# A windowed attention stage of six layers: order of the work within a unit, order of q and k, and the weights' load in six transfers

## The diff under test

It leaves the arithmetic as it is and reorders the work within a unit. TensorE does scores, projection, turning instead of scores, turning, projection; the mask is put into the scores' bank first instead of last. ScalarE takes the heads out at the front of the next unit, the turned weights behind the exponent, and the second square last, behind the values; GELU's table is loaded in unit 5 behind the inverse norms instead of just ahead of GELU. VectorE does the scaling last, and the multiplication with the layer norm's gain goes from VectorE to GpSimd. q is projected, scaled and carried ahead of k. The next layer's qkv weights come in six transfers in units 2 to 7 of the row `b == 1` instead of one in unit 0, and w1's load goes from unit 0 to unit 1.

```diff
 NLP = 13
-K, Q = 0, 1
+K, Q = 1, 0
 KQ, V = 0, 1
...
+QKV_CUTS = 6
...
                   "sq_first sq_act log_act rn_act v_out exp_act pt_out o_out xs_hi_act fsq_act fln_act frs_act gelu_act "
-                  "max_dve sub_dve sum_dve rec_dve rot_second rot_dve scale_dve resid_dve fxc_dve fmul_dve xh_dve hh_dve fres_dve "
+                  "max_dve sub_dve sum_dve rec_dve rot_second rot_dve scale_dve resid_dve fxc_dve fmul_dve xh_pool hh_dve fres_dve "
                   "split_hi split sqadd rotadd norm_pool xs_lo_pool")
...
-            def load_qkv(layer):
-                sp.dma_start(wraw, wqkv[layer, :, :]).then_inc(wqkv_in, 16)
+            def load_qkv(layer, cut):
+                cols = slice(cut * (3 * INNER // QKV_CUTS), (cut + 1) * (3 * INNER // QKV_CUTS))
+                sp.dma_start(wraw[:, cols], wqkv[layer, :, cols]).then_inc(wqkv_in, 16)
...
                 layer, b = n // B, n % B
-                if b == 1 and u == 0 and layer + 1 < DEPTH:
+                if b == 1 and 8 - QKV_CUTS <= u and layer + 1 < DEPTH:
                     need(sp, p["split"], piece(layer, 3, V))
-                    load_qkv(layer + 1)
+                    load_qkv(layer + 1, u - 8 + QKV_CUTS)
                 if b == 0 and u == 2 and 0 < layer < DEPTH:
...
                     load_out(layer)
-                if b == 1 and u == 0 and 0 < layer < DEPTH:
+                if b == 1 and u == 1 and 0 < layer < DEPTH:
                     need(sp, p["fa_mm"], 3 * (n - 1))
...
             sp.dma_start(lp, lparams.rearrange("l p c -> p l c")).then_inc(lp_in, 16)
-            load_qkv(0)
+            for cut in range(QKV_CUTS):
+                load_qkv(0, cut)
             load_out(0)
...
                 n, g = pi // GROUPS, pi % GROUPS
-                if kind == K:
+                if kind == Q:
                     need(pe, p["split"], piece(n // B, g, KQ))
...
                 need(pe, p["sub_dve"], un)
+                first = un % UNITS % 2 == 0
+                pe.matmul(bank[5][:, :], identb[:, :], maskb[:, 0:512] if first else maskb[:, 512:1024],
+                          start=True, stop=False)
                 if hf == 0:
+                    need(pe, q_in, 128 * (pi + 1))
                     need(pe, k_in, 64 * (pi + 1))
-                    need(pe, q_in, 128 * (pi + 1))
-                first = un % UNITS % 2 == 0
                 for wl in range(UW):
...
                     for hd in range(GH):
-                        pe.matmul(bank[5][WIN * hd:WIN * hd + WIN, at_:at_ + 64],
-                                  qbd[:, pi % 2, hd // 2, hd % 2, t0:t0 + WIN],
-                                  kb[:, pi % 2, hd // 2, t0:t0 + 2 * WIN],
-                                  start=(wl == 0), stop=False)
-                pe.matmul(bank[5][:, :], identb[:, :], maskb[:, 0:512] if first else maskb[:, 512:1024],
-                          start=False, stop=True).then_inc(p["s_mm"], 1)
+                        mm = pe.matmul(bank[5][WIN * hd:WIN * hd + WIN, at_:at_ + 64],
+                                       qbd[:, pi % 2, hd // 2, hd % 2, t0:t0 + WIN],
+                                       kb[:, pi % 2, hd // 2, t0:t0 + 2 * WIN],
+                                       start=False, stop=(wl == UW - 1))
+                mm.then_inc(p["s_mm"], 1)
...
                     need(pe, w1_in, 16 * (m // B + 1))
-                    need(pe, p["xh_dve"], m + 1)
+                    need(pe, p["xh_pool"], m + 1)
                     need(pe, p["fres_dve"], m)
...
                     scores(un)
+                if 0 <= i < 2 * NG:
+                    project(i)
                 if 0 <= un - 1 < NU:
                     turn(un - 1)
-                if 0 <= i < 2 * NG:
-                    project(i)
                 if 0 <= i - 1 < 2 * NG:
...
             def gelu(m):
-                act.preload_act_table_set("gelu_and_others")
                 for j, (f0, fn) in enumerate(FT):
...
                                    bias=lp[0:fn, m // B, L_B1G + j:L_B1G + j + 1]).then_inc(p["gelu_act"], 1)
-                act.preload_act_table_set("natural_log_exp_and_others")
...
                     gelu(m)
+                    act.preload_act_table_set("natural_log_exp_and_others")
...
                 n, u, i, pi = un // UNITS, un % UNITS, un + 4, un // 2
+                if 0 <= un - 2 < NU:
+                    heads_out(un - 2)
                 row_work(n, u)
-                if 0 <= un - 1 < NU:
-                    turned_out(un - 1)
                 if 0 <= i < 2 * NG:
...
                     exponent(un)
+                if 0 <= un - 1 < NU:
+                    turned_out(un - 1)
                 if 0 <= i - 1 < 2 * NG:
                     rnorm(i - 1)
+                if 0 <= pi + 1 < NG:
+                    values_out(pi + 1, un % 2)
+                if u == 5 and 0 <= n - 1 < ROWS:
+                    act.preload_act_table_set("gelu_and_others")
                 if 0 <= i < 2 * NG:
                     square_second(i)
-                if 0 <= pi + 1 < NG:
-                    values_out(pi + 1, un % 2)
-                if 0 <= un - 1 < NU:
-                    heads_out(un - 1)
                 if u == 1 and 0 <= n + 1 < ROWS:
...
                 need(dve, p["fmean_mm"], m + 1)
+                need(dve, p["xh_pool"], m)
                 dve.tensor_tensor(fxc, xf, bank[7][:, :], ALU.subtract).then_inc(p["fxc_dve"], 1)
...
             def normed_row(m):
-                layer = m // B
                 need(dve, p["frs_act"], m + 1)
                 dve.tensor_tensor(fxc, fxc, frs, ALU.mult).then_inc(p["fmul_dve"], 1)
-                need(dve, p["fmul_dve"], m + 1)
-                need(dve, p["fa_mm"], 3 * m)
-                dve.tensor_scalar(xh, fxc, lp[:, layer, L_G:L_G + 1], lp[:, layer, L_B:L_B + 1], ALU.mult, ALU.add) \
-                   .then_inc(p["xh_dve"], 1)
...
                 m = n - 1
+                if u == 4 and 0 <= m < ROWS:
+                    normed_row(m)
                 if u == 4 and 0 <= m - 1 < ROWS:
...
                     residual(m)
-                if u == 4:
-                    normed_row(m)
                 if u == 6:
...
                     sums(un)
+                if 0 <= i < 2 * NG:
+                    rotation_first(i)
                 if 0 <= i - 1 < 2 * NG:
                     scale(i - 1)
-                if 0 <= i < 2 * NG:
-                    rotation_first(i)
                 row_work(n, u)
...
+            def gained_row(m):
+                layer = m // B
+                need(pool, p["fmul_dve"], m + 1)
+                need(pool, p["fa_mm"], 3 * m)
+                pool.tensor_scalar(xh, fxc, lp[:, layer, L_G:L_G + 1], lp[:, layer, L_B:L_B + 1], ALU.mult, ALU.add) \
+                    .then_inc(p["xh_pool"], 1)
...
-                need(pool, wqkv_in, 16 * (layer + 1))
+                need(pool, wqkv_in, 16 * QKV_CUTS * (layer + 1))
                 last = GROUPS * (B * layer - 1) + g
...
                     rotate(i)
+                if u == 4 and 0 <= n - 1 < ROWS:
+                    gained_row(n - 1)
                 next_weights(n, u)
```

## The program it belongs to

```python
DIM = 128; DEPTH = 6; HEADS = 16; DIM_HEAD = 64; WINDOW = 32
INNER = HEADS * DIM_HEAD; DIM_INNER = int(DIM * 4 * 2 / 3); QK_SCALE = 8.0
def attn_layer(x, Wqkv, qs, ksc, Wo):
    qkv = x @ Wqkv
    q, k, v = jnp.split(qkv, 3, -1)
    q, k, v = (sh(q), sh(k), sh(v))          # one (n, 64) matrix for each head
    q = l2norm(q) * qs
    k = l2norm(k) * ksc
    q = q * cos * scale + rotate_half(q) * sin * scale
    k = k * cos * inv + rotate_half(k) * sin * inv
    out = local_attention(q, k, v)           # windows of 32, each sees itself and the one before
    return out.transpose(0, 2, 1, 3).reshape(b, n, INNER) @ Wo
def local_attention(q, k, v):
    ...
    sim = jnp.einsum('bhwie,bhwje->bhwij', bq, bk2) * QK_SCALE
    sim = jnp.where(mask, -jnp.finfo(sim.dtype).max, sim)
    attn = jax.nn.softmax(sim, -1)
    out = jnp.einsum('bhwij,bhwje->bhwie', attn, bv2)
def ffn_layer(x, g, bln, W1, b1, W2, b2):
    mu = x.mean(-1, keepdims=True)
    var = ((x - mu) ** 2).mean(-1, keepdims=True)
    xn = (x - mu) / jnp.sqrt(var + 1e-05) * g + bln
    a, gate = jnp.split(xn @ W1 + b1, 2, -1)
    return a * jax.nn.gelu(gate, approximate=False) @ W2 + b2
for i in range(DEPTH):
    x = attn_layer(shift_tokens(x), Wqkv[i], q_scale[i], k_scale[i], Wo[i]) + x
    x = ffn_layer(shift_tokens(x), ln_g[i], ln_b[i], W1[i], b1[i], W2[i], b2[i]) + x
```

## Baseline

| | before |
|---|---|
| median of 3 runs | 2061.99 us (2055.36 to 2062.19) |
| profiled execution, its own time | 2059.06 us |
| its span | 2057.2 us |
| PE (matmul) busy | 1838.6 us, 89% |
| PEld (weight load) busy | 1238.7 us, 60% |
| DVE busy | 1598.7 us, 78% |
| ACT busy | 1344.9 us, 65% |
| POOL busy | 1235.1 us, 60% |
| PE busy from 500 to 1700 us | 1133.5 us |
| granted TensorE clock from 500 to 1700 us | 0.98 to 1.00 of full speed |

### Its profile

How to read it: one execution, slowest core, us unless ns; L and a number is a source line. 1 busy time by engine, 2 the same in 40 slices (tenths; PEclk the granted TensorE clock), 3 DMA queues, 4 the chain that set the end, 5 groups by cost and what they waited for, 6 DMA issues and landing times.

```text
span 2057.2 us, 59103 instructions
## 1 busy us (share of the span) xinstructions
PE 1838.6 (89%) x23984; PEld 1238.7 (60%) x24176; DVE 1598.7 (78%) x2353; ACT 1344.9 (65%) x2323; POOL 1235.1 (60%) x1085
## 2 busy tenths in 40 slices
PE   6176889999899999999999999989999999789997
PEld 2034666666666666666666666666666666426774
DVE  3745878888788887888878888878888888348997
ACT  4344777777677776777667767776777767464444
POOL 1764656775556865658755677556776665103764
PEclk9679999999999999999999999999999999999999
DMA  4002454444544445443453444444444444110000
GB/s 126 0 0 55 111 134 104 104 102 109 137 107 99 101 121 135 108 107 97 119 141 95 99 108 107 128 113 107 108 108 111 108 109 100 46 48 0 1 1 21
DMA packets 110937, 187.12 MB, mean 91 GB/s; under 512 B 25678, under 2 KB 43724, under 8 KB 109772
## 3 DMA queue, kind: packets, MB, share of 16 engines
q1 hardware_dynamic: 110668, 183.32, 35.7%
HBM read 21.76 MB, written 1.05 MB: 11 GB/s over the span
## 4 chain that ended last, share of the span: by engine, by line
PE 39%; DVE 19%; ACT 18%; issue 10%; POOL 9%; DMA 3%; SPq 2%; DVEq 0%; ACTq 0%; POOLq 0%
DVE arena L1206 7%; PE bank L562 6%; DVE arena L1225 4%; PE bank L551 4%; POOL arena L1446 3%; POOL arena L1447 3%; PE bank L495 3%; PE bank L522 2%; PE bank L730 2%; PE bank L720 2%; PE bank L534 2%; ACT arena L903 2%; ACT arena L884 2%; DMA arena<-xres 2%; PE bank L470 2%
## 5 line engine op out<-in xcount | busy, mean ns | idle before, releaser
L1206 DVE SCALAR_TENSOR_TENSOR arena<-bank,arena 128x512 f32<-128x512 f32 x768 | 539.3, 744 | 111.2 <-POOL arena L1447 60.4
L1451 POOL TENSOR_TENSOR arena<-arena 128x512 f32<-128x512 f32 x192 | 200.6, 1045 | 501.9 <-DVE arena L1241 501.9
L903 ACT ACTIVATE arena<-bank 64x512 f32<-64x512 f32 x384 | 227.4, 592 | 124.1 <-PE bank L534 121.3
L1446 POOL TENSOR_TENSOR arena<-arena 128x512 f32<-128x512 f32 x192 | 247.2, 1287 | 51.7 <-DVE arena L1206 39.2
L551 PEld LDWEIGHTS bank<-arena 128*64 128x64 f32 x6144 | 194.7, 138 | 128.0 <-issue 122.1
L1447 POOL TENSOR_TENSOR arena<-arena 128x512 f32<-128x512 f32 x192 | 256.2, 1334 | 0.0
L1436 POOL TENSOR_TENSOR arena<-arena 128x512 f32<-128x512 f32 x192 | 245.7, 1280 | 10.4 <-ACT arena L879 10.4
L1225 DVE SCALAR_TENSOR_TENSOR arena<-bank,arena 128x1024 f32<-128x1024 f32 x192 | 232.1, 1209 | 16.5 <-ACT bank L886 11.8
L522 PE MATMUL bank<-arena 128*32 128x64 f32 x12288 | 215.2, 223 | 11.3 <-DMA arena<-arena 11.3
L551 PE MATMUL bank<-arena 128*64 128x64 f32 x6144 | 221.2, 225 | 1.1 <-ACT arena L903 1.1
L522 PEld LDWEIGHTS bank<-arena 128*32 128x32 f32 x12288 | 184.5, 111 | 60.9 <-issue 52.1
(11 more groups left out here) (243 smaller groups left out, 3746.9 us busy)
## 6 DMA issues: line engine op xcount, KB each, us to landing
arena<-arena SPq DMA_DIRECT2D x384, 128.0 KB
arena<-arena SPq DMA_DIRECT2D x768, 64.0 KB, 2.0
arena<-arena SPq DMA_DIRECT2D x96, 384.0 KB, 3.6
arena<-in_wqkv SPq DMA_DIRECT2D x6, 1536.0 KB, 8.2
arena<-arena SPq DMA_DIRECT2D x96, 96.0 KB, 3.5
arena<-in_wo SPq DMA_DIRECT2D x6, 512.0 KB, 4.9
xraw<-xres SPq DMA_DIRECT2D x24, 128.0 KB, 3.2
arena<-xres SPq DMA_DIRECT2D x24, 128.0 KB, 2.6
```

The lines of the kernel that those rows point to most:

```text
L903: ins = act.activation(pts[rows, :, k, :], bank[6][rows, :].rearrange("p (j c) -> p j c", j=4), ACT.Copy)
L1206: return dve.scalar_tensor_tensor(t4[:, o, :], bank[a][:, :], lp[:, i // 2 // GROUPS // B, gain:gain + 1], rot_s[:, at_ + t, :], ALU.mult, ...
L1446: pool.tensor_tensor(dst[:, 0, :], t4[:, 0, :], t4[:, 1, :], ALU.subtract)
L1451: pool.tensor_tensor(probs[:, un % 2], probs[:, un % 2], rc[:, un % 2, :, None].to_broadcast([128, UW, 2 * WIN]), ALU.mult) \
```

## A guess before measuring

The prediction took TensorE to set the pace in the attention stage. Three groups of waits, 31.6 us in 1200 us, made 42 us over the stage; less about 4 us given back, 2062 - 38 = 2024 us, between 2000 and 2050.

## Timing with the edit

The edit cost 5.0% of the run time.

| | before | after |
|---|---|---|
| median | 2059.43 us (4 runs) | 2161.31 us (4 runs, 2157.58 to 2164.87) |
| ratio to before | | 1.0497, 95% interval 1.0471 to 1.0522 |
| profiled execution, its own time | 2059.06 us | 2159.01 us |
| its span | 2057.2 us | 2157.2 us |
| granted clock, mean of the span | 0.968 | 0.956 |

What follows compares the result with a forecast made beforehand.

Steps and rivals of the forecast that it cites:

- The projection ahead of the turning: Attention stage: six projection matmuls give ScalarE time to empty bank 6; some 12.6 us of the turning's wait are real.
- The weights in six transfers: Row's load: weights no longer stand ahead of it, removing the mean's wait of 13.6 us in four times.
- The late operand before the scores: Scores: the late operand becomes k with four transfers instead of q with eight, so 5.4 us of waiting go.
- I give back about 4 us: VectorE, ScalarE, GpSimd: later scaling, later second square and an added operation a row cost about 4 us together.
- The strongest way to the other side: Attending matmuls wait 0.35 us per unit for turned weights: 67 us lost against 42 won, about 2087 us; slower had 0.05.
- The sum: Whole kernel: 42 us won over the attention stage, about 4 us given back, 2062 - 38 = 2024 us.

## Afterwards

### Why the prediction was wrong

**The main cause.** The change made the kernel 102 us slower (2161 against 2059 us), mostly because two of its reorderings together delay one load that it did not touch: the feed-forward row `xf`, which SyncE issues in unit 1 behind that unit's q or k transfers, and which the mean matmul at the end of unit 2 needs. ScalarE's second square was put behind the copy of the values, which in every second unit waits for the attending matmuls; GpSimd's rotation, VectorE's rotation and the scaling follow, and the scaling of unit 1 ends 9.5 us behind the unit's first score matmul instead of 7.0. And with q ahead of k, eight transfers instead of four go out behind that scaling and ahead of the load. The load was issued 6.3 us behind unit 2's first score matmul instead of 1.0, the mean waited 3.7 us in every row instead of 4.1 us at most in 4 rows of 18, and right behind such a wait the granted clock stood at 0.57 for 6 us, so that 64 score matmuls took 1.93 us instead of 1.10. Units 2 and 3 of a row became 4.2 us longer (3.55 + 0.63); 24 rows make 100 us. The late square has a second way to cost: the layer norm's gain, now on GpSimd, comes late, and the gate's unit 5 is 0.8 us longer, 20 us in 24 rows, which a unit 7 shorter by as much makes up for.

That this is the cause was shown by undoing it. With the square alone put back ahead of the copy the kernel took 2081 us, with k alone put back ahead of q 2077 us, with both 2026 us and the rest of the change in place. With the load alone issued ahead of q's transfers the mean waited no more and the kernel took 2096 us; there the scores waited for q instead, 24.4 us in 500 to 1700 us. The two reorderings are largely one chain: each undone alone gave back over 80 us, both together 135 us. The mean's wait follows the moment at which the load is issued, behind unit 2's first score matmul: 1.3 us with both undone, 0.9 us of waiting in all of 500 to 1700 us; 3.8 us with k ahead of q, 1.06 us a row; 4.7 us with the square put back, 2.3 us a row; 6.3 us in the change as made, 3.7 us a row. The reverse, done to the kernel before, fits: with q alone ahead of k the load was issued at 4.3 us, the mean waited 1.4 us a row, and the kernel took 2058 us, as before; with the square alone behind the copy it was issued at 2.2 us, the mean waited 6.9 us in all, and the kernel took 2069 us, 10 us more.

**Step by step.**

- *The projection ahead of the turning gives ScalarE time to empty bank 6, and the turning's wait goes.* Right. The turning waited 21.2 us in 500 to 1700 us before, of which some 12.6 us were real and the rest stood for mask matmuls that the trace lacks, and not at all after. The projection's wait of 8.5 us, which the forecast did not count as won, went too, and unit 7 became 0.83 us shorter. What the moved table load has of this was not tried alone.
- *"The weights in six transfers no longer stand ahead of the row's load, which removes the mean's wait (13.6 us, four times)."* Wrong for the wait; in the change as made, something else stood ahead of the load. The weights did hold up the load before: in the five rows concerned its second transfer took 6.4 to 8.0 us from issue to landing, after the change 2.3 us, and with the square and k put back the mean waits 0.9 us in all of 500 to 1700 us instead of 13.6. But that the six transfers did it is not shown. With the weights in one transfer and only q ahead of k, the load was issued about 3 us later, behind their landing, and took 2.3 us as well. The cut was not tried alone.
- *The late operand before the scores is k with four transfers instead of q with eight, so the 5.4 us of waiting there go.* They went. The step that failed is that the forecast looked only at the scores as the one who waits for q. Others stand behind q's transfers in SyncE's order, and in unit 1 the row's load is one of them: it now has 8 x 0.62 us of issues ahead of it instead of 4 x 0.62 us.
- *"I give back about 4 us, since VectorE scales later, ScalarE squares the second half later, and GpSimd gets an operation a row."* This is the second step that failed, a term far too small: 4 us for the three together. It did not look at where the late square stands: behind an instruction that waits for PE. It started 8.95 us behind the unit's first score matmul in unit 0 instead of 5.49. Putting it back won 81 us. The late scaling was rightly small: scaling early again changed 2161 to 2157 us, which is within the noise, and with the square in its place it made the kernel 14 us slower. The gate waited 0.9 us a row, with the layer norm's gain now on GpSimd, only while the square was late (unit 5 9.84 us, with the square back 8.65).
- *The strongest way to the other side* was a wait of the attending matmuls for the turned weights, 0.35 us in each unit, 2087 us. It did not come: 0.3 us in one unit of 135. The direction was warned of with the wrong mechanism.
- *The sum.* 42 us were to be won. With the two costly parts undone the rest of the change runs at 0.9846 of before, 32 us in 2058, so most of the winnings were real; the forecast missed what the order on two other engines, ScalarE and SyncE, would do with them. That this kernel's 2026 us lie beside the forecast 2024 is in part chance: units 0 and 6 are 0.2 us longer than before, and part of the gain is the projection's wait, neither of which the sum had.

ScalarE's order mattered because an instruction that is ready does not pass one that waits: the square started 0.5 us behind the copy (1044.39 against 1043.90), 8.95 us behind the unit's first score matmul, and put back ahead of the copy it started at 5.72 us, so its input had been there. The Trainium skill, PSUM — Partial Sum Buffer, section "Engine vs sequencer instructions", says that the queues of ScalarE, VectorE and GpSimd are strictly first in, first out; this case's trace agrees, with 2.38 us of ScalarE idle ahead of the copy and the square behind it. The fall of the clock is told by the Trainium skill, TensorE: Matmul & The Clock Gate, section "HAM oscillation — how this bites in real kernels", as a loop in which the wait for a DMA lets the clock fall and the next stretch starts slow. The trace agrees: 0.57 over the 6 us right behind the 3.15 us wait, and 1.00 after them.

What stays open: something in the rest of the change costs 0.2 us in units 0 and 6 (8.60 and 7.75 us, before 8.40 and 7.55) and 0.1 us in unit 2 without a wait (6.97, before 6.88). It may be the mask's matmul first instead of last; that was not tried alone, nor were the weights' cut, the move of the table load and the gain on GpSimd. How the 4.2 us in units 2 and 3 split between wait and halved clock is read from the trace, not from a run. Why unit 3 became 0.53 us shorter with only q ahead of k, which is part of why that cost nothing, is not shown either.

### What to carry to other kernels

Before an instruction is moved on an engine, look at what it will stand behind, and whether that one waits: its price is the wait of its new neighbour, passed on to everyone who needs its result. Before the order of transfers on one DMA-issuing engine is changed, list everything that is issued behind them in the same unit and when its reader starts; a load without slack pays for every transfer put ahead of it (0.62 us each here). And when a change bundles several reorderings and comes out slower, undo them one at a time, and then those that helped together: here two of the reorderings hid a gain of 1.5%.

### What the runs showed of the hardware that was not expected

- Waits that are alike in kind differ in price by what the clock does behind them. With k put back ahead of q in the kernel after, the mean waited 1.06 us in every row, 2.1 us at most, and the granted clock over 500 to 1700 us was 1.00; in the change as made it waited 3.7 us in every row and the clock was 0.97. In between, with the second square put back, it waited 2.3 us a row, 3.5 at most, and the clock was 0.98.
- GpSimd did the layer norm's gain and bias (128x512, one input) in 0.77 us, where VectorE had taken 1.40 us for the same operation in the kernel before.
- A load issued while large weights were in flight came late, and issuing it later brought it in earlier. In the rows with the weights' loads the second transfer of the row's load was issued about 2 us behind unit 2's first score matmul and landed 8.5 to 9.9 us behind it; with q ahead of k alone it was issued at about 5 us and landed at 6.9 to 7.6 us.
